# Cross-attention and a mixture of experts on one core: two places for spare blocks, the first maximum ahead of normalization, the second attention turned by DMA, and the second rows requested behind the first

### Which function is being tuned?

```python
def attention(teacher_logits, teacher_features, Wq, bq, Wk, bk):
    query = einsum('bnc,dc->bnd', teacher_features, Wq) + bq
    key = einsum('bnc,dc->bnd', teacher_features, Wk) + bk
    attention = softmax(einsum('bnd,bmd->bnm', query, key), axis=-1)
    return einsum('bln,bmn->blm', teacher_logits, attention)

def ffn(x, ...):                    # E = 8 experts, top 2, I = 352; shared expert IS = 1408
    probs = softmax(einsum('bsh,eh->bse', x, gate_w))
    top_w, top_i = top_k(probs, 2)  # weights normalized to sum 1
    # each chosen expert: (silu(x @ w_gate) * (x @ w_up)) @ w_down, weighed and summed
    shared_out = (silu(x @ sw_gate) * (x @ sw_up)) @ sw_down
    return moe_out + shared_out * sigmoid(x @ shared_gate_w)

x = x + attention(layernorm(x), ctx_1024, ...)
x = x + ffn(layernorm(x), ...)
```

### What does the change do?

- The places of the stages of batch 1's attention move: its weights are rounded by rows into halves (`attn_row_high`, `attn_row_low`) and turned by DMA transposes instead of TensorE transposes; its mix comes at hidden tile 3 instead of 2, in two PSUM banks instead of four.
- The first down product of batch 0 waits for the exponentials and the turned x of batch 1 instead of its mix.
- In the first attention, `row_max(0, 0)` goes ahead of `normalize(0, 0)`, and the split of the router's weights goes behind the first `x_low`.
- The sync engine waits for the first rows before it requests the second.
- Spare blocks alternate between two sets of 128 output rows, and an add that follows a spare block doesn't wait for it.
- The last hidden tile is turned within the down product of the block before.
- GpSimd's split of unit tile 3 waits for `hlo_ready` instead of `normed_ready[1]`.

```diff
 AT_POINT_FIRST = {
     (0, "gate"): [("logits_before", 0)],
     (0, "up"): [("route_before", 0), ("x_low", 0)],
-    (1, "gate"): [("attn_lows", 0)],
-    (1, "up"): [("attn", 0), ("attn", 1), ("attn", 2), ("attn", 3)],
-    (1, "down"): [("assign", 0)],
-    (2, "gate"): [("mix", 0), ("mix", 1), ("mix", 2), ("mix", 3)],
-    (2, "up"): [("stats2", 0)],
+    (1, "gate"): [("attn_high", 0), ("attn_high", 1)],
+    (1, "up"): [("attn_low", 0), ("attn_low", 1), ("attn_high", 2), ("attn_high", 3)],
+    (1, "down"): [("attn_low", 2), ("attn_low", 3), ("assign", 0)],
     (2, "down"): [("halves_before", 0)],
-    (3, "gate"): [("norm2", 0)],
-    (3, "up"): [("halves", 0)],
+    (3, "gate"): [("mix", 0), ("mix", 1), ("mix", 2), ("mix", 3)],
+    (3, "up"): [("stats2", 0)],
+    (4, "gate"): [("norm2", 0)],
+    (4, "up"): [("halves", 0)],
...
+            sp.wait_ge(x0_loaded, 16)
             load_rows(1, x1_loaded)
...
                 for i in range(RT):
-                    sp.wait_ge(a_row_low, RT * (b - 2) + i + 1)
-                    sp.dma_start(by_tile(place(b).attnT, i), attn_rows[:, i, :],
-                                 transpose=True).then_inc(aT_in[b - 2], 16)
+                    sp.wait_ge(a_row_low, RT * (b - 1) + i + 1)
+                    sp.dma_start(by_tile(place(b).attnT, i), place(b).attn_rows[:, i, :],
+                                 transpose=True).then_inc(aT_in[b - 1], 16)
...
-            for j in range(2, 8):
+            for j in range(2, 6):
+                load_unit_tile(j)
+            turn_attention(1)
+            for j in range(6, 9):
                 load_unit_tile(j)
             turn_h(1)
...
                 for n in range(NBLK - MIN_BLK):
-                    pool.dma_start(xs_dram[SPARE + n * P:SPARE + (n + 1) * P, :],
-                                   pad_row[:, :]).then_inc(spare_filled, 16)
+                    spare = xs_dram[SPARE + n * P:SPARE + (n + 1) * P, :]
+                    if n % 2:
+                        pool.dma_start(spare[:, 0:TOKEN], pad_row[:, 0:TOKEN]).then_inc(spare_filled, 16)
+                        pool.dma_start(spare[:, TOKEN:XW], pad_odd[:, :]).then_inc(spare_filled, 16)
+                    else:
+                        pool.dma_start(spare, pad_row[:, :]).then_inc(spare_filled, 16)
...
-            pool.wait_ge(normed_ready[1], RT)
+            pool.wait_ge(hlo_ready, KC)
             for j in range(3, POOL_TILES):
                 split_unit_tile(j)
...
-            weigh(NBLK - 2)
             last_hidden_high()
+            weigh(NBLK - 2)
             weigh(NBLK - 1)
...
+                    nc.vector.tensor_tensor(same_place[:, 1:NBLK], same_expert[:, 1:NBLK], ended[:, 0:NBLK - 1, E - 1],
+                                            ALU.add)
...
+            row_max(0, 0)
             normalize(0, 0)
+            row_max(0, 1)
+            scale_attn(0, 0)
+            row_max(0, 2)
+            scale_attn(0, 1)
+            row_max(0, 3)
+            scale_attn(0, 2)
+            x_low(0, 0)
             gw_ps = bank[7][:, 0:KC * NL].rearrange("p (k e) -> p k e", k=KC)
...
-            scale_attn(1, 0)
             for c in range(KC):
                 h_low(c)
-            scale_attn(1, 1)
-            scale_attn(1, 2)
+            inverse_sum(1, 0)
+            inverse_sum(1, 1)
+            inverse_sum(1, 2)
...
                         if t == 0:
-                            pe.wait_ge(added, RT * b + RT)
+                            pe.wait_ge(exp_done, RT * b + RT)
+                            pe.wait_ge(xlo_ready, KC * b + KC)
...
+                    if k == NBLK - 2 and c == DC - 1:
+                        turn_last_hidden()
```

More of the change, by code:

```diff
@@ L131, in build_xattn_moe @@
     DUMP = SPARE + (NBLK - MIN_BLK) * P
+    SPARE_FILLS = NBLK - MIN_BLK + (NBLK - MIN_BLK) // 2
     META = H
@@ L184, in four_banks @@
         def four_banks(b, stage):
-            return first_two(b) and (b == 0 or stage != "logits") and stage != "assign"
+            return first_two(b) and (b == 0 or stage not in ("logits", "mix")) and stage != "assign"
         def att_bank(b, stage, i):
@@ L229, in build_xattn_moe @@
         hx16 = [a.bitcast(F16).rearrange("p (t h) -> p t h", t=RT) for a in (hx_even, hx_odd[:, :])]
-        attn_rows = normed_own.rearrange("p t h -> p (t h)").bitcast(F16).rearrange("p (t n) -> p t n", t=RT)
         class AttentionPlace:
@@ L238, in __init__ @@
                 self.attnT = attn_space.rearrange("p (a t n) -> p a t n", a=2, t=RT)
+                self.attn_rows = normed.rearrange("p t h -> p (t h)").bitcast(F16).rearrange(
+                    "p (t n) -> p t n", t=RT)
                 front = attn_space.bitcast(F32)
@@ L328, in build_xattn_moe @@
         pad_id = sb("pad_id", [P, 1], I32)
+        pad_odd = sb("pad_odd", [P, XW - TOKEN], F32)
         count = sb("count", [P, E], F32)
@@ L343, in build_xattn_moe @@
         same_expert = sb("same_expert", [P, NBLK], F32)
+        same_place = sb("same_place", [P, NBLK], F32)
         pad_full = sb("pad_full", [P, E], F32)
@@ L400, in build_xattn_moe @@
         xT_in = [sem(f"xT_in{b}") for b in range(2, B)]
-        aT_in = [sem(f"aT_in{b}") for b in range(2, B)]
+        aT_in = [sem(f"aT_in{b}") for b in range(1, B)]
         hT_in = [sem(f"hT_in{b}") for b in range(1, B)]
@@ L513, in turn_h @@
                                  transpose=True).then_inc(hT_in[b - 1], 16)
-            for j in range(2, 8):
+            for j in range(2, 6):
+                load_unit_tile(j)
+            turn_attention(1)
+            for j in range(6, 9):
                 load_unit_tile(j)
             turn_h(1)
-            for j in range(8, UT):
+            for j in range(9, UT):
                 load_unit_tile(j)
@@ L546, in _ @@
             sp.wait_ge(table_ready, 1)
-            sp.wait_ge(spare_filled, 16 * (NBLK - MIN_BLK))
+            sp.wait_ge(spare_filled, 16 * SPARE_FILLS)
             for b in range(B):
@@ L589, in routing_constants @@
                 nc.gpsimd.tensor_copy(pad_row[:, TOKEN:TOKEN + 1], pad_id[:, :]).then_inc(pad_ready, 1)
+                nc.gpsimd.tensor_scalar(pad_odd[:, :], pad_id[:, :].broadcast_to([P, XW - TOKEN]), P, None,
+                                        ALU.add).then_inc(pad_ready, 1)
             def fill_spare():
-                pool.wait_ge(pad_ready, 1)
+                pool.wait_ge(pad_ready, 2)
                 for n in range(NBLK - MIN_BLK):
-                    pool.dma_start(xs_dram[SPARE + n * P:SPARE + (n + 1) * P, :],
-                                   pad_row[:, :]).then_inc(spare_filled, 16)
+                    spare = xs_dram[SPARE + n * P:SPARE + (n + 1) * P, :]
[4 more added lines that the diff above has]
+                        pool.dma_start(spare, pad_row[:, :]).then_inc(spare_filled, 16)
             def split_unit_tile(j):
@@ L677, in _ @@
             fill_spare()
-            pool.dma_start(out[NT:NT + P, :], pad_row[:, 0:H]).then_inc(spare_filled, 16)
+            for n in range(2):
+                pool.dma_start(out[NT + n * P:NT + (n + 1) * P, :], pad_row[:, 0:H]).then_inc(spare_filled, 16)
             send_rows(0)
@@ L695, in _ @@
                 pool.wait_ge(rows_stored[t], 16)
-            pool.wait_ge(spare_filled, 16 * (NBLK - MIN_BLK + 1))
+            pool.wait_ge(spare_filled, 16 * (SPARE_FILLS + 2))
             for k in range(NBLK):
@@ L742, in attn_row_high @@
                 act.wait_ge(inv_ready, RT * b + n + 1)
-                if n == 0:
+                if n == 0 and b >= 2:
                     act.wait_ge(x_row_low, b - 1)
-                nc.scalar.activation(attn_rows[:, n, 0:S], place(b).expo[:, n, :], ACT.Copy,
+                elif n == 0:
+                    act.wait_ge(x_turned, KC * b + KC)
+                nc.scalar.activation(place(b).attn_rows[:, n, 0:S], place(b).expo[:, n, :], ACT.Copy,
                                      scale=inv_sum[:, n:n + 1]).then_inc(a_row_high, 1)
@@ L802, in attention @@
                         x_row_halve(b)
-                    elif stage == "attn":
-                        attn_high(b, i)
                     elif stage == "attn_high":
@@ L923, in _ @@
                     weigh(k - 1)
+            last_hidden_high()
             weigh(NBLK - 2)
-            last_hidden_high()
             weigh(NBLK - 1)
@@ L1007, in attn_row_low @@
             def attn_row_low(b, n):
-                dve.wait_ge(a_row_high, RT * (b - 2) + n + 1)
-                nc.vector.scalar_tensor_tensor(out=attn_rows[:, n, S:2 * S], in0=place(b).expo[:, n, :],
-                                               scalar=inv_sum[:, n:n + 1], in1=attn_rows[:, n, 0:S],
+                dve.wait_ge(a_row_high, RT * (b - 1) + n + 1)
+                nc.vector.scalar_tensor_tensor(out=place(b).attn_rows[:, n, S:2 * S], in0=place(b).expo[:, n, :],
+                                               scalar=inv_sum[:, n:n + 1], in1=place(b).attn_rows[:, n, 0:S],
```

(26 more changed lines are left out.)

### Where does the old version spend its time?

The page is one execution under the profiler, slowest core; times in us unless marked ns, Lnnn a source line. Parts: engine busy times, 40 slices in busy tenths (PEclk is TensorE's granted clock), DMA queues, the critical chain, the costliest instruction groups (busy, mean ns, idle before and its releaser), DMA issues.

```text
span 681.8 us, 10320 instructions
## 1 busy us (share of the span) xinstructions
PE 653.4 (96%) x3426; PEld 333.1 (49%) x3426; DVE 301.3 (44%) x703; ACT 229.1 (34%) x341; POOL 163.6 (24%) x134
## 2 busy tenths in 40 slices
PE   8889999999999999999999999999999999999990
PEld 5454444444444444444444444455555555555550
DVE  3998574525523445432549874452222222222220
ACT  3445143313620223630434543432222322222320
POOL 2560180004000004100344360013222222222221
PEclk9989999999999999999999999999999999999996
DMA  8531097313430313430167886447879888878962
GB/s 278 186 92 48 1 304 211 114 58 131 95 61 0 57 37 125 125 63 0 31 169 250 309 302 173 141 118 129 131 128 132 132 131 133 135 126 139 131 74 31
DMA packets 146899, 85.77 MB, mean 126 GB/s; under 512 B 109721, under 2 KB 131481, under 8 KB 146850
## 3 DMA queue, kind: packets, MB, share of 16 engines
q1 hardware_dynamic: 134722, 56.25, 35.6%
q0 software_dynamic: 10544, 27.30, 18.2%
q10 hardware_dynamic: 1584, 1.57, 0.7%
HBM read 32.76 MB, written 27.29 MB: 88 GB/s over the span
## 4 chain that ended last, share of the span: by engine, by line
PE 75%; DVE 8%; DMA 8%; SPq 2%; issue 2%; ACT 1%; POOL 1%; POOLq 0%; ACTq 0%
PE bank L1594 27%; PE bank L1642 16%; PE bank L1609 14%; PE bank L1669 9%; PE bank L1451 5%; DMA hidden<-hT 3%; DMA out<-staging,token_blk 2%; DMA staging<-L_ffn_w_gate 2%; PE bank L1408 1%; SPq L531 1%; DMA arena<-x 1%; PE bank L1417 1%; POOL arena L641 1%; DVE arena L1288 1%; DVE stats L936 1%
## 5 line engine op out<-in xcount | busy, mean ns | idle before, releaser
L1594 PE MATMUL bank<-hT,arena 128*128 128x512 f16 x1056 | 237.7, 379 | 0.5 <-DVE prod L1314 0.5
L1594 PEld LDWEIGHTS bank<-hT,arena 128*128 128x128 bf16 x1056 | 102.6, 98 | 126.2 <-issue 4.6
L1642 PE MATMUL bank<-arena,hx_odd 128*128 x936 | 145.9, 313 | 0.0
L1609 PE MATMUL bank<-arena,hidden 128*128 128x512 bf16 x528 | 120.4, 379 | 0.0
L1642 PEld LDWEIGHTS bank<-arena,hx_odd 128*128 128x128 f16 x936 | 90.8, 97 | 54.0 <-issue 0.9
L657 POOL DMA_INDIRECT out<-staging,token_blk x39 | 61.1, 1566 | 163.5 <-ACT staging L913 133.1
L1351 DVE TENSOR_TENSOR prod<-silu_sb,bank 128x352 f32<-128x352 f32 x39 | 20.3, 521 | 149.8 <-PE bank L1642 149.8
L1669 PE MATMUL bank<-arena,hidden 128*128 (+1 forms) x351 | 82.3, 379 | 3.5 <-DMA hidden<-hT 1.7
L1609 PEld LDWEIGHTS bank<-arena,hidden 128*128 128x128 bf16 x528 | 51.3, 98 | 63.1 <-issue 2.3
L1314 DVE TENSOR_TENSOR prod<-silu_sb,bank 128x512 f32<-128x512 f32 x44 | 30.1, 685 | 73.8 <-PE bank L1594 69.7
L875 ACT ACTIVATE silu_sb<-bank 128x512 f32<-128x512 f32 x44 | 26.2, 595 | 104.4 <-PE bank L1594 104.2
(11 more groups left out here) (190 smaller groups left out, 512.8 us busy)
## 6 DMA issues: line engine op xcount, KB each, us to landing
staging<-L_ffn_w_gate SPq DMA_DIRECT2D x6, 704.0 KB, 5.2
staging<-L_ffn_w_up SPq DMA_DIRECT2D x6, 704.0 KB, 5.9
arena<-x SPq DMA_DIRECT2D x3, 1024.0 KB, 7.4
out<-arena POOLq DMA_DIRECT2D x3, 1024.0 KB, 4.8
staging<-L_ffn_w_down SPq DMA_DIRECT2D x6, 512.0 KB, 4.8
staging<-L_ffn_sw_gate SPq DMA_DIRECT2D x11, 256.0 KB, 3.1
staging<-L_ffn_sw_up SPq DMA_DIRECT2D x11, 256.0 KB, 3.7
staging<-L_ffn_sw_down SPq DMA_DIRECT2D x11, 256.0 KB, 4.6
```

The costliest lines, as they stand in the source:

```text
L1594: op = nc.tensor.matmul(ps[:, :], weights[:, j, wp, kind, c * P:(c + 1) * P], hT[:, t % 2, hp, c, :], start=(c == 0 and s == 0), stop=(c = ...
L1609: op = nc.tensor.matmul(out_ps[i][:, :], hidden[:, j % 3, hp, i * P:(i + 1) * P], weights[:, j, wp, DOWN, :], start=(j == 0 and s == 0), s ...
L1642: op = nc.tensor.matmul(ps[:, 0:I], xT[:, k % X_SLOTS, xp * KC + c, :], arena[:, bass.ds(at + (part_at(0, part) + wp * low_gap(part) + c * ...
```

### How long did it take before?

| what | value |
|---|---|
| median of 3 runs | 683.58 us |
| the profiled execution's own time | 683.55 us |
| its span in the trace | 681.8 us |
| TensorE busy | 653.4 us (96%) |
| VectorE busy | 301.3 us (44%) |
| ScalarE busy | 229.1 us (34%) |
| GpSimd busy | 163.6 us (24%) |
| TensorE idle, 0 to 50 us | 7.5 us |
| TensorE idle, 50 to 70 us | 1.1 us |
| TensorE idle, 665 to 682 us | 16.0 us |
| longest line in the chain that ended last | L1594, 27% |

### What was predicted before the run?

TensorE, busy 653.4 of 681.8 us, was taken as the bound: only removed matmul work and idle time around the dense stretch could win. 683.6 - 0.2 (first attention) - 3.2 (second) - 4.0 (end) = 676.2 us, range 674.3 to 679.3.

### Faster or slower?

The edit saved 0.97% of the run time.

The changed kernel takes 676.93 us, the median of 4 runs (676.35 to 678.02), against 683.77 us (683.12 to 683.99, 4 runs) for the kernel before beside it. The ratio is 0.9903, with a 95% interval of 0.9886 to 0.9921: about 6.6 us, or 1%, faster. Gains "by the ratio" are taken from such ratios; the plain difference of the medians can be some tenths of a microsecond off (here 6.8 us).

A forecast was written before the change was run, and what follows sets the result against it.

The forecast's parts named there:

- The end: Last blocks' serial output adds: the last can start at about 666.3 us instead of 670.34; 4.0 us saved.
- The risk that overlapping adds land no earlier: Strongest counter-case: TensorE stalls 8 us or more before the mix and overlapping adds land no earlier; about 685 us; slower 0.03.
- The second attention: Before the mix: 2.36 us of TensorE transposes and 1.09 us of waiting go, some 0.3 us stall may return; net 3.2 us.
- The first attention: From 14.7 us: first maximum ahead of normalization keeps VectorE's work, GpSimd's split starts within 0.3 us; 0 to 0.5 us.
- The request of the second rows: At the start: requesting the second rows later starts nothing earlier that counts.

### Why was the prediction right?

The prediction said 676.2 us, in a range of 674.3 to 679.3 us; measured were 676.93 us, 6.6 us less than the kernel before by the ratio of 0.9903 (0.9886 to 0.9921). The main cause is the end: GpSimd's adds of the last blocks no longer wait for each other. With the two places for spare blocks alone the kernel took 680.54 us against 684.25 us for the kernel before on the same chip (ratio 0.9950, 3.4 us less by it), and with the last hidden tile turned earlier as well 679.85 us (0.9940, 4.1 us less). The second cause is the second attention: with that part alone the kernel took 681.95 us against 684.25 us (0.9971, 2.0 us less). What the new order of the first attention adds, in which the prediction's reasoning failed, is not settled.

- **The end, forecast 4.0 us: right.** Before, the last add started 3.60 us after its block was weighed, as it waited for the add before it to land; after, 0.28 us. TensorE's wait for the last hidden tile fell from 1.50 to 0.60 us. From the last expert product of the gate and up weights to the last add it took 10.5 us before and 6.5 us after. The prediction had to assume that blocks 36 to 38, the last of the 39, are spare. The trace bears it out for block 36: the add of block 37 was issued at 661.15 us, 3.71 us after that of block 36, and was released by ScalarE, not by that add.
- **The risk that overlapping adds land no earlier: it did not come true.** The spans last 11.2 to 11.7 us after the last add is issued, in the kernels with overlap and without it.
- **The second attention, forecast 3.2 us: right in mechanism, a little too large.** TensorE's 2.36 us of transposes and the 1.09 us of waiting before them are gone. The forecast gave back 0.3 us for a mix that waits for the DMA transposes. The mix started late by 0.16 us by the profile's own count, 0.33 us from start to start, as the last of them landed at about 70.3 us. That the size fits so well is partly luck: the forecast had VectorE's last low half at 67 us and the landing at 71 us, and both came 0.7 to 1.0 us earlier, while the mix was due 0.7 us earlier too. It left out a second small wait: VectorE makes the low halves of x (59.07 to 61.53 us) before `prod`, and TensorE's next product started 0.41 us late for it. Counted from the first shared product to the one behind the mix, the path is 2.7 us shorter; the kernel with this part alone shows 2.1 to 2.6 us over the whole shared stage, and 2.0 us by its ratio (0.9 to 3.1 us).
- **The first attention, forecast 0 to 0.5 us with 0.2 us in the sum: the step that missed, and its worth stays open.** In the profiled executions the first shared product started 0.75 us earlier (48.56 to 47.81 us). The argument was that VectorE's work is the same in both orders, that VectorE is nearly full, and that GpSimd's split of the weights, which waits for the last scaling, would start within 0.3 us of its old time. It started 0.92 us earlier (24.14 to 23.22 us), of which the earlier arrival of x explains 0.16 us. Ahead of the normalization VectorE stands idle for 1.17 us in the old order, waiting for GpSimd's inverse deviation, and later for another 0.25 us, waiting for ScalarE, before its first scaling; in the new order neither wait is there, and VectorE waits for TensorE's first energy instead. In five traces of kernels with the old order the split starts 13.7 us after x arrives; in three with the new order it starts 9.1 us after the first maximum, which starts 1.06 us after the first energy. By these distances the order gives an estimated 0.8 us in the changed kernel's execution (x at 10.28 us, first energy at 13.05 us), but only 0.2 us with the arrivals of the kernel before (first energy at 13.79 us), which is the trace that the forecast was read from; so its number fits there, while its reason, the constant sum, misses what decides. With normalization put ahead of the first maximum again, the kernel took 679.8 us against 678.77 us for one with the new order on the same chip (ratios 0.9932 and 0.9904, with overlapping intervals).
- **What else sets the start: TensorE's clock.** Neither the prediction nor the order explains why the kernel with the second attention alone, with the old order and the same arrivals, had its first shared product at 47.15 us, 0.66 us before the changed kernel. The granted clock was halved for about 3.4 us once in each of the eight traces: at 43 to 49 us in five of them, the kernel before and the changed kernel among them, and at 18 to 24 us in the other three. From the split to the first shared product it took 24.4 us in the kernel before and 24.6 us in the changed one with the late stretch; with the early stretch 23.9 us with the old second attention and 23.2 us with the new one. The last two also show 0.7 us of the second attention that the forecast left out, as VectorE no longer scales a row tile ahead of the low halves of h; the halved clock hid it in the changed kernel's trace.
- **The request of the second rows, forecast as nothing: right.** Without the wait for the first rows the kernel took 676.6 us (ratio 0.9892 against the changed kernel's 0.9903), and its first shared product started at 47.9 us. In the new order the arrival of x no longer sets this stretch: x arrived at 9.48, 10.28 and 11.11 us in three traces with the new order, and the first shared product came 33.5, 33.7 and 33.5 us after the first maximum, which waits for TensorE's energy, not for x.
- **What the prediction didn't have:** in the changed kernel's trace TensorE waited 0.76 us for unit tile 9, one of the shared expert's weight tiles, whose load stood behind DMA transposes that took 20.55 us to issue. It takes back what the start gave above the forecast, so that in this trace two misses of 0.5 to 0.8 us nearly cancel, which is luck. It isn't a steady cost: the wait is missing in three other traces with the same loading order, and with tile 9 loaded first the ratio stayed at 0.9904.

In the profiled executions the terms add up: 4.0 us at the end, 2.7 us in the second attention and 0.75 us at the start, less 0.76 us for tile 9, make 6.7 us, and the span fell by 6.7 us.

### What carries over to other kernels?

Read the end of a kernel from its last instruction backwards: a wait that costs nothing in the steady state, since each add lands before the next is due (4.8 us from issue to landing in the median, 5.5 us a block), costs its whole length at the last few blocks, where the work behind it runs out. Give writes that don't need an order different places, so that none of them has to wait. And when an engine looks full, look at the moment before it fills up: what is needed later can go into the idle time that stands ahead, but only if its input is there by then, and that can differ from one execution to the next. A mark early in a single trace carries such differences, of arrival and of clock, of the same size as a small gain; compare it between several traces before it is taken for the effect of a change.

### What did the runs show of the hardware?

- **A tiny VectorE operation can be held until the GpSimd one beside it ends.** The timeline of the changed kernel, in which GpSimd's split of tile 3 was moved:

```profile
51.07 3.10 POOL L619 TENSOR_TENSOR arena<-staging,arena 128x1536 bf16<-128x1536 f32 x1
...
52.02 2.17 DVE L1048 TENSOR_SCALAR exp_in<-logits 128x4 f32<-128x4 f32 x1
```

  This operation on 4 elements a partition took 0.17 us in the kernel before, where GpSimd was idle at that point; here it took 2.17 us and ended at 54.19 us, with GpSimd's operation (54.17 us). The Trainium skill (SBUF — State Buffer, Who interferes with whom) says that VectorE and GpSimd share a pair of ports, which one of them holds for a whole instruction, and that a `tensor_scalar` in its two-port mode can need it. The trace agrees with that rule, down to the end at the same moment. Here it delayed the router's exponential and put off VectorE's `prod` to 54.20 us, an estimated 0.2 us later than TensorE's product allowed by the distances in the kernel before. TensorE had shared products to run, but VectorE's chain had no visible gap from there to the late `prod` at 61.45 us, so up to 0.2 us of TensorE's 0.41 us there may come from it. That was not tried apart.
- **The issue of a DMA transpose can stretch many times over.** In the changed kernel the twelve transposes of attention weights took 1.23 to 1.34 us each to issue, and the four of batch 1's rows, issued while GpSimd sent rows to the experts' regions, 20.55 us together. The same four took 9.84 to 11.85 us in the three kernels with the old second attention, 17.01 to 20.55 us in the four with the new one, and 11.59 us with tile 9 loaded first, 8 us later. What in the traffic does it was not tried.
- **TensorE's clock was halved once near the start of each profiled execution.** In each of the eight traces the granted clock fell from 1.00 to 0.50 (2.4 to 1.2 GHz) for about 3.4 us, and stayed at 1.00 otherwise from 9 to 50 us. In the changed kernel it was halved from about 43.2 us on, when TensorE had stood idle for 2.4 us; in the kernel before it was halved from 45 us on, 0.8 us into work that followed 2.62 us of idle time. The sixteen transposes took 3.59 and 3.00 us so, and 2.03 us with the clock at 1.00. Where the halved clock came at 18 to 24 us instead, GpSimd's split started as long after the arrival of x as elsewhere (13.7 us), so it cost nothing up to there. What decides between the two places was not tried.
- **The arrival of the first loads differs from run to run.** The first rows of x landed between 9.48 and 11.60 us in eight traces. With the second rows requested at once it was 9.48 to 11.60 us, with the request held back 10.28 to 11.11 us, so the earliest and the latest arrival are both from kernels that request at once.
